# Block key products of a delta-rule recurrence: their copies one batch later, the first 256 steps in groups of four

### What is the reference?

```python
def step(state, qkv):
    q_t, k_t, v_t = qkv
    v_old = jnp.einsum('bhd,bhde->bhe', k_t, state)
    delta = jnp.clip(v_t - v_old, -CLAMP, CLAMP)
    update = jnp.clip(BETA * k_t[..., :, None] * delta[..., None, :], -CLAMP, CLAMP)
    state = state + update
    ...
    o = jnp.clip(jnp.einsum('bhij,bhj->bhi', state, q_t), -CLAMP, CLAMP)
...
h = jax.nn.gelu(jnp.einsum('td,edf->etf', x, W1) + b1[:, None, :])
eo = jnp.einsum('etf,efd->etd', h, W2) + b2[:, None, :]
out = jnp.einsum('te,etd->td', w, eo)
```

### What was edited?

ScalarE's copies of the block products that TensorE makes in batch 2 and later (`late_fills`) are issued in the next batch, after its delta, its base and its scaling. The products of blocks 0 and 1 are made for four heads at a time over four banks (3, 4, 1, 2), in batches 0 to 3; those of block 0 (`early_fills`) come before the batch's up product. The down products of batches 4 and 5 are no longer split around the gathered state, and the first two wait for block 1's copies, whose banks they use. In the stage before, the memset of `gather` goes from GpSimd to VectorE, and the writing of its diagonal moves behind the first bounds and terms.

```diff
@@ -1476,7 +1476,6 @@
                 lane_of = c.ident[:].rearrange("p (h d) -> p d h", d=DN).unsqueeze(3)
                 nc.gpsimd.tensor_copy(spread[:].rearrange("p d (h e) -> p d h e", e=DN),
                                       lane_of.broadcast_to([P, DN, H, DN])).then_inc(filled, 1)
-                nc.gpsimd.memset(k.gather[:], 0.0).then_inc(filled, 1)
                 nc.gpsimd.memset(bounds[:], OPEN).then_inc(cleared, 1)
                 nc.gpsimd.memset(terms[:, :, :, CUT:], 0.0).then_inc(cleared, 1)
 
@@ -1560,15 +1559,9 @@
                 chain.link(nc.vector.tensor_copy(k.same_head[:].rearrange("p (h d) -> p h d", d=DN),
                                                  k.of_head[:].unsqueeze(2).broadcast_to([P, H, DN])))
                 chain.link(nc.vector.tensor_scalar(k.minus_beta[:], k.same_head[:], -BETA, None, ALU.mult))
+                nc.vector.memset(k.gather[:], 0.0).then_inc(filled, 1)
                 chain.mark(nc.vector.memset(k.delta[:], 0.0))
                 chain.mark(nc.vector.memset(key3[:, COUPLES:, :], 0.0))
-                dve.wait_ge(filled, 2)
-
-                diagonal = bass.AP(tensor=k.gather[:].tensor, offset=k.gather[:].offset,
-                                   ap=[[DN * P, P], [P + 1, DN], [DN, H]])
-                chain.mark(nc.vector.tensor_scalar(diagonal, k.of_head[:].unsqueeze(1).broadcast_to([P, DN, H]), -BETA,
-                                                   None, ALU.mult))
-
                 def unit(i, n, to):
 
                     dve.wait_ge(rooted, i + 1)
@@ -1600,6 +1593,12 @@
                                                  k.size[:, 0:first].unsqueeze(2).broadcast_to([P, first, 2])))
                 chain.mark(nc.vector.tensor_copy(
                     terms[:, 0:first, :, BASE:BASE + 1].rearrange("p n g o -> p n (g o)"), start3[:, 0:first]))
+                dve.wait_ge(filled, 2)
+
+                diagonal = bass.AP(tensor=k.gather[:].tensor, offset=k.gather[:].offset,
+                                   ap=[[DN * P, P], [P + 1, DN], [DN, H]])
+                chain.mark(nc.vector.tensor_scalar(diagonal, k.of_head[:].unsqueeze(1).broadcast_to([P, DN, H]), -BETA,
+                                                   None, ALU.mult))
                 unit(1, "q", k.q)
                 for d in range(1, DN, 2):
                     dve.wait_ge(spread_made, d + 1)
@@ -1666,6 +1665,10 @@
 
             return range(m - 4, m - 3) if 4 <= m < CHUNKS else range(m - 4, downs) if m == CHUNKS else range(0)
 
+        def split_down(m):
+
+            return downs_of(m) if m >= 6 else range(0)
+
         def up_bank(n):
 
             return c.ps[sum_bank if n == 1 else 0]
@@ -1673,10 +1676,23 @@
         def fills_of(m):
 
             b, i = divmod(m, PER_BLOCK)
-            if m < 2:
-                return [(0, range(4 * m + x, 4 * m + x + 2)) for x in (0, 2)]
-            x = i - (2 if b == 0 else 1)
-            return [(b + 1, range(2 * x, 2 * x + 2))] if b + 1 < blocks and 0 <= x < 4 else []
+            if m < 4:
+                return [(m // 2, range(4 * (m % 2), 4 * (m % 2) + 4))]
+            if b == 0 or b + 1 >= blocks or not 1 <= i <= 4:
+                return []
+            return [(b + 1, range(2 * (i - 1), 2 * i))]
+
+        def early_fills(m):
+
+            return fills_of(m) if m < 2 else []
+
+        def late_fills(m):
+
+            return fills_of(m) if m >= 2 else []
+
+        def fill_bank(b, n):
+
+            return c.ps[(3, 4, 1, 2)[n % 4] if b < 2 else (3, 4)[n % 2]]
 
         def fill_number(b, n):
 
@@ -1890,12 +1906,12 @@
 
                     cols = BLOCK_COLUMNS
                     for n in numbers:
-                        pe.wait_ge(gram_copied, fill_number(b, n) + 1 - len(numbers))
+                        pe.wait_ge(gram_copied, fill_number(b, n) + 1 - (4 if b < 2 else 2))
                     for x in range(2):
                         for n in numbers:
                             rows = slice(32 * (n % 4), 32 * (n % 4 + 1))
                             product = nc.tensor.matmul(
-                                c.ps[fill_banks[n % len(numbers)]][:, x * cols:(x + 1) * cols],
+                                fill_bank(b, n)[:, x * cols:(x + 1) * cols],
                                 own_key[rows, 2 * (n // 4) + x, b * P:(b + 1) * P],
                                 k.key3[rows, b * PER_BLOCK * PAIR:b * PER_BLOCK * PAIR + cols // 3, :].rearrange(
                                     "p n c -> p (n c)"), start=True, stop=True)
@@ -1948,7 +1964,7 @@
                             pe.wait_ge(carried, passed(m - 1))
                         nc.tensor.matmul(c.ps[base_bank][:, 0:3 * n], c.ident[:],
                                          k.start3[:, targets, :].rearrange("p n c -> p (n c)"), start=True, stop=False)
-                    for n in downs_of(m):
+                    for n in split_down(m):
                         down(n, (0,))
                     if m >= 1:
                         if m >= 2:
@@ -1972,14 +1988,18 @@
                                                  k.key3[:, rows, :].rearrange("p n c -> p (n c)"), start=True,
                                                  stop=True).then_inc(passed_on, 1)
                     for n in downs_of(m):
-                        down(n, (2, 3))
+                        if n < 2:
+                            pe.wait_ge(gram_copied, fill_number(1, fills))
+                        down(n, (2, 3) if m >= 6 else range(f_tiles))
+                    for b, numbers in early_fills(m):
+                        fill(b, numbers)
                     for n in ups_of(m):
                         e, f = divmod(n, f_tiles)
                         if n >= 2:
                             pe.wait_ge(gelued, n)
                         nc.tensor.matmul(up_bank(n)[:], k.w1[:, e, f * P:(f + 1) * P], c.xnT[:, 0, :], start=True,
                                          stop=True).then_inc(up_done, 1)
-                    for b, numbers in fills_of(m):
+                    for b, numbers in late_fills(m):
                         fill(b, numbers)
                     for e in added_after(m):
                         add_up(e)
@@ -2003,7 +2023,7 @@
                 def copy_fill(b, n):
 
                     number, cols = fill_number(b, n), BLOCK_COLUMNS
-                    bank = c.ps[fill_banks[n % 2]]
+                    bank = fill_bank(b, n)
                     act.wait_ge(gram_made, number + 1)
                     if b > 0 and n == 0:
                         act.wait_ge(written, 16 * (PER_BLOCK * b - EARLY))
@@ -2068,7 +2088,10 @@
                             base_copied, 1)
                         for n in downs_of(m - 1):
                             scale(n)
-                    for b, numbers in fills_of(m):
+                        for b, numbers in late_fills(m - 1):
+                            for n in numbers:
+                                copy_fill(b, n)
+                    for b, numbers in early_fills(m):
                         for n in numbers:
                             copy_fill(b, n)
         st.end()
```

### What does the profiler show before the change?

How to read it: one execution, slowest core, us unless ns; L and a number is a source line. 1 busy time by engine, 2 the same in 40 slices (tenths; PEclk the granted TensorE clock), 3 DMA queues, 4 the chain that set the end, 5 groups by cost and what they waited for, 6 DMA issues and landing times. The chain is left out here.

```text
span 897.6 us, 13748 instructions; the slowest of 8 cores (889.9 to 897.6 us)
## 1 busy us (share of the span) xinstructions
PE 722.9 (81%) x4320; PEld 436.4 (49%) x4320; DVE 537.0 (60%) x2128; ACT 372.9 (42%) x958; POOL 112.3 (13%) x235
## 2 busy tenths in 40 slices
PE   1499699999579999456787687888757999995996
PEld 0244336666445566423344454555424556653564
DVE  4867256656525677448565759689844557612643
ACT  2245356555345565334423233343323446653221
POOL 0010014434122334220000000000013000000000
PEclk9999799999877799857757669688878679986999
DMA  4230397000100000024023324151020600000000
GB/s 123 55 98 0 61 147 218 1 1 2 48 9 1 1 2 1 7 58 132 3 66 17 93 42 82 47 78 62 5 79 11 201 1 3 1 1 0 1 1 12
DMA packets 43687, 39.74 MB, mean 44 GB/s; under 512 B 14768, under 2 KB 35664, under 8 KB 43488
## 3 DMA queue, kind: packets, MB, share of 16 engines
q1 hardware_dynamic: 43616, 38.88, 19.2%
HBM read 37.36 MB, written 6.75 MB: 49 GB/s over the span
## 5 line engine op out<-in xcount | busy, mean ns | idle before, releaser
L889 POOL TENSOR_SCALAR a_probs<-a_probs,a_rinv 128x512 f32<-128x512 f32 (+3 forms) x128 | 76.6, 612 | 147.5 <-DVE a_rinv L1075 147.5
L1755 DVE TENSOR_TENSOR_SCAN d_results<-l_terms,l_bounds 128x81 f32<-128x81 f32 (+9 forms) x256 | 80.5, 314 | 11.3 <-DMA d_gram<-grams 8.3
L1767 DVE TENSOR_TENSOR l_terms<-d_gram,d_results 128x6 f32<-128x6 f32 (+9 forms) x525 | 74.5, 195 | 0.1
L931 PE MATMUL ps<-a_KT,a_QT 64*128 64x512 f32 (+3 forms) x256 | 69.0, 598 | 2.5 <-ACT a_probs L1002 1.0
L942 PEld LDWEIGHTS ps<-ident,a_probs 128*128 128x128 f32 x416 | 45.6, 144 | 44.0 <-POOL a_probs L889 38.5
L942 PE MATMUL ps<-ident,a_probs 128*128 128x128 f32 x416 | 62.0, 289 | 4.6 <-ACT a_PT L1015 3.3
L1062 DVE TENSOR_REDUCE a_top<-ps 128x1 f32<-128x512 f32 x64 | 41.4, 686 | 36.9 <-PE ps L931 36.9
L955 PE MATMUL ps<-a_PT,a_V 128*64 128x128 f32 x832 | 61.8, 288 | 0.0
L1923 PE MATMUL ps<-l_w,d_hT 128*128 128x128 f32 x256 | 60.1, 354 | 0.7 <-ACT d_weighted L2020 0.6
L1002 ACT ACTIVATE a_probs<-ps,a_top 128x512 f32<-128x512 f32 x64 | 43.5, 685 | 40.9 <-DVE a_top L1062 40.9
L2735 ACT ACTIVATE a_PT<-ps 128x512 f32<-128x512 f32 (+1 forms) x96 | 45.5, 529 | 34.7 <-PE ps L2579 22.6
(11 more groups left out here) (439 smaller groups left out, 1486.5 us busy)
## 6 DMA issues: line engine op xcount, KB each, us to landing
d_gram<-grams SPq DMA_DIRECT2D x28, 336.0 KB, 3.8
copies<-table SPq DMA_DIRECT2D x1, 5120.0 KB, 35.6
bias<-copies SPq DMA_DIRECT2D x4, 1024.0 KB, 13.0
l_w<-in_L_ffn_W_dram SPq DMA_DIRECT2D x16, 256.0 KB, 6.1
bias<-in_all_latents_dram SPq DMA_DIRECT2D x8, 256.0 KB, 5.2
l_wg<-in_L_ffn_wg_dram SPq DMA_DIRECT2D x8, 192.0 KB, 5.2
l_wu<-in_L_ffn_wu_dram SPq DMA_DIRECT2D x8, 192.0 KB, 5.2
l_wd<-in_L_ffn_wd_dram SPq DMA_DIRECT2D x8, 192.0 KB, 5.3
```

The source lines that it names most:

```text
L889: nc.gpsimd.tensor_scalar(probs[:, n % PROBS, 0:width], probs[:, n % PROBS, 0:width], rinv[:, n:n + 1], 1.0, ALU.mult, ALU.mult).then_inc( ...
L931: nc.tensor.matmul(c.ps[n % S_BANKS][:, 0:a.keys(m) * P], queries, keys, start=True, stop=True).then_inc(scored, 1)
L1755: return nc.vector.tensor_tensor_scan(line(results, p % (2 * PAIR)), line(terms, term_at(p)), line(bounds, bound_at(p)), 0.0, ALU.subtract ...
L1767: return nc.vector.tensor_tensor(to, coefs, both(p).unsqueeze(2).unsqueeze(3).broadcast_to([P, 2, n, 3]), ALU.mult)
```

### How long did it take before?

| | us |
|---|---|
| median of 3 runs | 900.92 (900.53 to 910.03) |
| profiled execution, its own time | 900.57 |
| its span, slowest core | 897.6 (all cores 889.9 to 897.6) |
| PE busy | 722.9 (81%) |
| DVE busy | 537.0 (60%) |
| ACT busy | 372.9 (42%) |
| stretch of the recurrence, 424 to 640 us: PE busy | 173.1 |
| the same stretch: DVE busy | 156.8 |
| the same stretch: ACT busy | 77.2 |

### What happened to the run time?

The edit saved 3.8% of the run time.

The changed kernel takes 867.98 us (median of 4 runs, 865.30 to 870.03) where the kernel before takes 900.72 us (median of 4): a ratio of 0.962, 95% interval 0.954 to 0.970. It lies inside the forecast range, near its lower end. Ratios are taken over fast runs alone: of the seven runs of the kernel before that were taken beside the experiments, one, of 937.74 us with one die at a lower clock, is left out.

The account below looks back on a forecast made before the run. The prediction took a loop between VectorE, TensorE and ScalarE to bound the recurrence. Savings of about 6, 4, 8 and 8 us made 26 us, less 1 us for TensorE's lack of slack: likeliest 876 us, range 866 to 890.

Parts of the forecast that it names:

- Batches 0 and 1: Start of the recurrence: products ahead of the up product and four banks remove a wait for copies, about 6 us saved.
- The feared case: Four heads' products don't overlap, a group costs two times 1.77 us, batch 4's wait delays later batches: about 903 us; 0.04.
- Batches 2 to 5: Block 1's products in two groups instead of four, less a wait for copies in batch 4: about 4 us saved.
- The load at batch 8: Block 1's copies end about two batches earlier, so VectorE's 7.94 us wait for its load goes: 8 us saved.
- the eight later batches with products save about 1 us each: 8 us: Later batches that make products: copies behind the next batch's delta save about 1 us per batch, 8 us together.
- the 1.22 us of idle before the turn: TensorE's idle before turning the delta: claimed as what is freed per batch with products, not VectorE's whole wait.
- The stage ahead: Stage before the recurrence: the moved memset and diagonal are worth under 1 us either way.
- TensorE is now nearly without slack there: TensorE has almost no idle left after the change, so 1 us is taken off the 26 us sum.

### Why was the prediction right, and where its steps failed?

The kernel went from 900.72 to 867.98 us. The main cause: in the loop between the engines VectorE waits less for TensorE's gathered state, 10.3 us in place of 43.1 on the slowest cores, as ScalarE's copies stand ahead of the delta no longer (from batch 2 on) or for a shorter time (in batches 0 and 1), and TensorE, with less idle, gets a higher clock in most stretches. Two parts of the change do this. With the copies one batch later and nothing else the kernel took 0.985 of the time of before; with the groups of four, their early place and the small moves in the stage ahead, but the copies in their old batch, 0.975; with both 0.962.

- **Batches 0 and 1: about 6 us forecast, 9.3 measured** (16.3 to 12.5 us from the start of the recurrence to VectorE's mask in batch 1, 10.6 to 5.1 us from there to the mask in batch 2; the same when the copies stay in their batch). The early place and the four banks did what was forecast: sixteen products over four row groups took 0.99 us, as long as eight over two. The Trainium skill says of this, in "TensorEngine Tiling (Array Packing)", section Tiling Modes, that different tiles can execute weight loads and matmuls in parallel; this trace agrees, with 16 matmuls in 0.99 us at full clock. The feared case, products of four heads that don't overlap, did not come about. The forecast left out the clock: from the mask of batch 1 to that of batch 2 it was 0.50 on all eight cores and is 1.00 after. An estimate from the rows of one core each, with the same instructions at either clock (up product 2.06 and 1.13 us, two groups 1.77 and 0.98 each, turn 0.64 and 0.41, gathered state 0.79 and 0.45), puts about 3 of the 5.5 us there down to it; no run has the old order of batch 1 at the higher clock.
- **Batches 2 to 5: about 4 us forecast, 5.3 measured** (masks of batches 2 to 6), with the 1.9 us wait of the first down product for the copies in batch 4 that was foreseen.
- **The load at batch 8: 8 us forecast, 6.2 measured** over that stretch on the median core, where the wait had been 5.2 us; the 7.9 us of before were the slowest core's. The forecast had the copies of block 1 end about two batches earlier; they end in batch 4 in place of batch 5, a little over one batch earlier, as they are themselves deferred. It was enough. The grouping does this: with it and the copies in their old batch there is no wait, with the copies deferred and no grouping the wait is 10.2 us.
- **The step that failed: "the eight later batches with products save about 1 us each: 8 us".** They saved 21.2 us, 2.65 each, and 12.2 us went again in the batches behind them, around loads whose waits were not forecast. Net 9.0 us, so the sum hardly shows it.
  - The first half of the miss is TensorE's clock. The forecast took the 1.22 us of idle before the turn for all that is freed. It is about all that the order is worth: with the deferral, two cores that ran at a clock of 0.73 took 36.8 us for a block's six batches against 40.3 before, 0.9 us for each of the four with products. But the granted clock rose from 0.75 and 0.77 to 0.97 and 1.00 of 2.4 GHz (at the lower level, 1.2 GHz, eight products take 1.77 us, at the higher 0.98), and that gave the other two thirds. In these batches the idle costs the clock: with two useless matmuls in that idle and the copies left ahead of the delta, the clock went to 1.00 in both stretches and the first of them from 40.3 to 32.8 us. The idle is not all that counts: on the two cores at 0.73 the clock had fallen in a load wait and stayed at 0.50 for 26 us in which TensorE was busy without a break. That a TensorE at rest falls to the lower level and activity releases it is what the Trainium skill states in "TensorE: Matmul & The Clock Gate", Part 1; the traces agree on the fall, 0.75 with the idle and 1.00 with it filled, and on the release only in part, since those 26 us of activity did not bring it.
  - The second half is the load. A copy that is a batch later starts the block's write a batch later, and the batches up to its use pass in less time: on the slowest core the load was issued 13.5 us after the write, and VectorE waits 5.5 us at batch 16 and 4.9 us at batch 24 (medians of the cores) where it had waited for nothing. The other 1.8 of the 12.2 us come with a lower clock, 1.00 around these batches before and 0.75 with the waits. With the copies moved about 2 us earlier, still behind the delta, the waits fell to 2.9 us each. The prediction applied exactly this reasoning to block 1, where the copies came earlier, and not to blocks 2 and 3, where they came later.
- **The stage ahead: "under 1 us either way", 0.9 us gained.**
- **"TensorE is now nearly without slack there", 1 us taken off:** TensorE is busy for 91% and 90% of the two later stretches, where it was busy for 86%, so the words hold; no stretch shows a cost of 1 us for it. That its busy time in the whole kernel fell from 722.9 to 698.4 us for the same matmuls fits the higher clock.

The range held by luck in this step: the two halves of its miss have opposite signs. The 30.9 us of the recurrence and 0.9 us of the stage ahead make 31.8 of the 32.7 us; the rest is within what cores differ by. What was not tried is the change with the idle put back at the same order; that the clock is worth about 7 us for a block rests on the added matmuls, which fill the idle and add work at once, and on the two cores that ran the same order at both clocks.

### What carries over to other kernels?

When an in-order engine has work for later standing ahead of a result that closes a loop, move it behind that result, but look up which transfer its last piece starts, and count the time from there to the transfer's use at the new, faster pace. A gap in TensorE's work can cost more than its length: read the granted clock on both sides of it, and take the loop's matmuls at either level. A few matmuls that nobody needs, placed in the gap, can show in one run how much of a wait is really the clock; read every core, as single cores can stay at the lower level.

### What did the runs show of the hardware?

Added work can pay: two matmuls of 256 columns into unread columns, in the idle of batches with products, brought the kernel to 0.981 of its time, with the clock of two stretches up from 0.75 and 0.77 to 1.00. Work alone did not bring the clock back in every case: with the copies deferred and nothing else, it fell on all cores in a load wait, and on two of them stayed at 0.50 through 26 us in which TensorE was busy all the time, so that six batches took 36.8 instead of 30 us. And matmuls of 32 rows on four row groups took hardly more time than on two: 0.99 us for sixteen, 0.98 for eight.
